# A graph network kernel: in the first layer's piece rounds, turned rows are copied ahead of sums, sums are made two rounds ahead, and some constants are made later

### What is the reference?

```python
def spline_basis(pseudo):                  # [E, 3]
    pos = pseudo * (KS - 1)                # KS = 5
    i0 = clip(floor(pos), 0, KS - 2); frac = pos - i0
    # 8 corners: basis = product of frac or 1 - frac, idx = flat index into K = 125
def spline_conv(x, row, col, basis, idx, W, b):
    z = einsum('ni,kio->nko', x, W).reshape(N * K, Fout)
    msg = einsum('es,eso->eo', basis, z[col[:, None] * K + idx])
    out = segment_sum(msg, row, N); deg = segment_sum(1, row, N)
    return out / maximum(deg, 1)[:, None] + b

h = elu(spline_conv(ones((N, 1)), row, col, basis, idx, stn1_w, stn1_b))   # the first layer
h = elu(spline_conv(h, row, col, basis, idx, stn2_w, stn2_b))
h = elu(h @ stn3_w + stn3_b); t = h @ stn4_w + stn4_b
new_pseudo = clip(pseudo + t[col] - t[row], 0, 1)
out = spline_conv(x, row, col, *spline_basis(new_pseudo), conv_w, conv_b)
result = layernorm(x + out)
```

### Which lines change?

In the piece rounds ScalarE copies the turned rows of a round directly behind its weighed rows and ahead of the next sums, and TensorE turns a round directly behind its weighing and makes the sums of the round after next behind that. The sums of the first two rounds are made and copied before the first weighing. On VectorE the inverse degrees and five cleared tiles, which stood ahead of the first batch of hats, come behind the second `cross`.

```diff
-            t = ch.did(nc.vector.tensor_scalar(g["inv_degree"][:, :], g["deg"][:, :], 1.0, None, ALU.max))
...
-            dve.sem_inc(const_done, 1)
+            def later():
+
+                t = ch.did(nc.vector.tensor_scalar(g["inv_degree"][:, :], g["deg"][:, :], 1.0, None, ALU.max))
+                ch.need(t)
+                ch.did(nc.vector.reciprocal(g["inv_degree"][:, :], g["inv_degree"][:, :]))
+                nc.vector.memset(ovn[:, :], 0.0)
+                nc.vector.memset(g["ovn_i"][:, :], 0.0)
+                nc.vector.memset(g["ov_lo"][:, :], 0.0)
+                nc.vector.memset(g["ov_hi"][:, :], 0.0)
+                ch.need(ch.did(nc.vector.memset(no_x[:, :], 0.0)))
+                dve.sem_inc(const_done, 1)
+
             dve.wait_ge(rec_o_in, 16)
             for m in range(2):
                 make(ch, m * (OB // 2), BASE + m * BATCH, BATCH)
                 for i in range(OB // 2):
                     n = m * (OB // 2) + i
                     cross(n, n % 2, i, OT)
+                    if n == 1:
+                        later()
...
+            add(2, 0, OT, NM)
+            add(3, 1, OT, NM)
+            hold(pe, mini_taken, 1, held["pe"])
             for w in range(ALWAYS):
-                if w + 1 < ALWAYS:
-                    add(2 * w + 2, 0, OT, NM)
-                    add(2 * w + 3, 1, OT, NM)
-                if w > 0:
-                    turn(w - 1, both)
-                else:
-                    hold(pe, mini_taken, 1, held["pe"])
                 weigh(2 * w + 1, w, sums_o[:, w % 2 * 2:w % 2 * 2 + 2], both)
-            turn(ALWAYS - 1, both)
+                turn(w, both)
+                if w + 2 < ALWAYS:
+                    add(2 * w + 4, 0, OT, NM)
+                    add(2 * w + 5, 1, OT, NM)
...
             take_sums(0, 0, 0, NM, sums_o)
             take_sums(1, 1, 1, NM, sums_o)
+            take_sums(2, 0, 2, NM, sums_o)
+            take_sums(3, 1, 3, NM, sums_o)
             for w in range(ALWAYS):
-                if w + 1 < ALWAYS:
+                take_rows(w, 2 * F)
+                take_turned(w, over[:, 2 * w:2 * w + 2, :], 2)
+                if w + 2 < ALWAYS:
                     for u in range(2):
-                        take_sums(2 * w + 2 + u, u, (w + 1) % 2 * 2 + u, NM, sums_o)
-                if w > 0:
-                    take_turned(w - 1, over[:, 2 * w - 2:2 * w, :], 2)
-                take_rows(w, 2 * F)
-            take_turned(ALWAYS - 1, over[:, OB - 2:OB, :], 2)
+                        take_sums(2 * w + 4 + u, u, w % 2 * 2 + u, NM, sums_o)
```

### What does the profiler show before the change?

How to read it: one execution, slowest core, us unless ns; L and a number is a source line. 1 busy time by engine, 2 the same in 40 slices (tenths; PEclk the granted TensorE clock), 3 DMA queues, 4 the chain that set the end, 5 groups by cost and what they waited for, 6 DMA issues and landing times. The chain is left out here.

```text
span 3066.5 us, 71889 instructions
## 1 busy us (share of the span) xinstructions
PE 2088.0 (68%) x24833; PEld 1727.1 (56%) x24833; DVE 1870.6 (61%) x5327; ACT 1186.5 (39%) x1896; POOL 2073.6 (68%) x2135
## 2 busy tenths in 40 slices
PE   4666555555554047477788877778777778988886
PEld 4566555554454034256656655556555657777775
DVE  8888767777774039454454444454445477777775
ACT  3444333433332045232233332233332256666554
POOL 1777777777777733377777777777777537777772
PEclk7555555555555569789999989999989969999998
DMA  2000000000000020232222222222222122222221
GB/s 101 4 3 3 3 3 3 3 3 3 3 3 3 3 52 0 55 48 55 56 55 49 55 47 56 55 54 51 55 46 56 45 41 29 30 26 30 30 28 20
DMA packets 217163, 97.16 MB, mean 32 GB/s; under 512 B 194238, under 2 KB 197668, under 8 KB 216736
## 3 DMA queue, kind: packets, MB, share of 16 engines
q0 software_dynamic: 63904, 47.85, 9.3%
q1 hardware_dynamic: 152824, 44.10, 6.3%
q10 hardware_dynamic: 260, 2.56, 0.2%
HBM read 69.77 MB, written 24.97 MB: 31 GB/s over the span
## 5 line engine op out<-in xcount | busy, mean ns | idle before, releaser
L275 POOL DMA_INDIRECT slots<-record,slot_i x784 | 759.9, 969 | 305.5 <-issue 246.6
L1629 POOL DMA_INDIRECT feattwo<-table,index x800 | 757.4, 947 | 257.8 <-issue 237.9
L1519 PE MATMUL agg_pstwo<-aparttwo,basistwo 128*125 128x256 f32 x1600 | 447.5, 442 | 215.2 <-DVE aparttwo L1348 159.1
L1519 PEld LDWEIGHTS agg_pstwo<-aparttwo,basistwo 128*125 128x125 f32 x1600 | 343.9, 222 | 315.0 <-issue 251.4
L1886 POOL DMA_INDIRECT t_far<-t_nodes,t_index x296 | 359.5, 1215 | 90.3 <-issue 90.3
L535 PE MATMUL lookup<-places,hot_t 128*128 128x75 f32 x1568 | 344.2, 408 | 109.2 <-ACT hot_t L601 109.2
L1348 DVE TENSOR_TENSOR aparttwo<-feattwo,factorstwo 128x1024 f32<-128x1024 f32 x200 | 243.2, 1216 | 273.1 <-DMA feattwo<-table,index 266.6
L535 PEld LDWEIGHTS lookup<-places,hot_t 128*128 128x128 f32 x1568 | 326.3, 315 | 131.5 <-issue 131.5
L1437 ACT COPY aggtwo<-agg_pstwo 125x1024 f32<-125x1024 f32 x200 | 202.4, 1012 | 484.5 <-PE agg_pstwo L1519 484.5
L1537 PE MATMUL rows_pstwo<-aggtwo,wttwo 125*64 125x64 f32 x9728 | 295.2, 222 | 51.7 <-ACT aggtwo L1443 18.6
L1537 PEld LDWEIGHTS rows_pstwo<-aggtwo,wttwo 125*64 125x64 f32 x9728 | 289.5, 138 | 69.5 <-issue 69.2
(11 more groups left out here) (325 smaller groups left out, 3636.1 us busy)
## 6 DMA issues: line engine op xcount, KB each, us to landing
feattwo<-table,index POOLq DMA_INDIRECT x800, 2.5
x_slots<-x_part SPq DMA_DIRECT2D x25, 512.0 KB
apart<-x_slots SPq DMA_DIRECT2D x400, 32.0 KB
slots<-record,slot_i POOLq DMA_INDIRECT x784, 2.1
slots<-zeros SPq DMA_DIRECT2D x1, 5544.0 KB, 21.9
t_far<-t_nodes,t_index POOLq DMA_INDIRECT x296
apart_o<-x_slots SPq DMA_DIRECT2D x208, 8.0 KB
rec<-slots SPq DMA_DIRECT2D x12, 224.0 KB, 2.5
```

The lines of the kernel that those rows point to most:

```text
L275: pool.indirect_dma_start(slots, bass.IndirectOffsetOnAxis(ap=slot_i[:, u, j:j + 1], axis=0), record[:, u, j, :], None).then_inc(sent[u], 16)
L1519: last = nc.tensor.matmul(agg_ps[:K, at, j * NQ * F:(j + 1) * NQ * F], basis[:, i % 2, j, :], apart[:, i % 2, j].rearrange("p q f -> p (q ...
L1629: pool.indirect_dma_start(feat[:, h.feat, j, :], None, table, bass.IndirectOffsetOnAxis(ap=index[:, h.feat, j:j + 1], axis=0)).then_inc(ca ...
```

### What were the times without the change?

| | |
|---|---|
| median of 3 runs | 3066.96 us (3065.79 to 3073.33) |
| the profiled execution | 3068.28 us, span 3066.5 us |
| its granted TensorE clock, mean | 0.772 |
| busy: PE, DVE, ACT, POOL | 68%, 61%, 39%, 68% |
| first layer within the span | from 1079 us to about 1250 us |
| its seven piece rounds | from 1090 us to 1140.8 us |

### What was expected?

The prediction took the chain through ScalarE, not TensorE's arithmetic, to bound the first layer's piece rounds. Five shorter rounds (9.2 us) and moved constants (1.2 us) summed to 10.4 us less, giving 3056.6 us, range 3052.5 to 3060.5.

### What happened to the run time?

Run time stayed within half a per cent, down by 0.33%.

The changed kernel takes 3060.51 us (median of 8 runs, 3055.99 to 3066.24), the kernel before 3071.01 us (median of 8, 3065.79 to 3077.24). The ratio is 0.9967, interval 0.9957 to 0.9977: 0.33% or 10.1 us less, and by the interval between 7 and 13 us less. (The medians themselves lie 10.5 us apart.) The profiled execution after took 3066.24 us, the slowest of its eight, with a mean granted clock of 0.777.

What follows compares the result with a forecast made beforehand.

Steps and rivals of the forecast that it cites:

- The main cause: First layer's piece rounds: turned rows copied ahead of sums cut a round from 7.13 to 5.3 us, 9.2 us over five.
- In line before, side by side after: Piece rounds: 2.4 us of weighing and 3.5 us of copying stand in line; after the change weighing runs beneath the copies.
- The constants: Layer's start on VectorE: 1.23 us of constants move to where VectorE waits for the first sums, saving 1.2 us.
- The last round keeps its 3.9 us: Last piece round, outside the five that have sums to copy: it was to stay at 3.9 us.
- What follows moves as a whole: Behind the piece rounds: first base blocks and table hang on the last turned rows and should move as a whole.
- The way to the other side that the prediction named: Changed TensorE clock or late GpSimd and VectorE operands for the middle batch cost more than saved: some 3071 us; slower, 0.03.

### Why was the prediction right in its mechanism and missed its range by 0.01 us?

- **The main cause, right.** In the kernel before, ScalarE, which takes its work in program order, copied 3.5 us of sums ahead of the turned rows, and TensorE could not weigh again until those were copied; 2.4 us of weighing and 3.5 us of copying followed one another. With the turned rows copied first they overlap: in a round of the changed kernel TensorE weighs from 1111.91 to 1114.31 us, and ScalarE copies sums from 1111.58 to 1115.09. That is what made the kernel 0.33% faster: the five rounds that copy sums fell from 35.47 to 26.22 us, 9.25 us, where 9.2 us had been forecast (5.24 us a round, rounded to 5.3; measured 5.06 to 5.34). With ScalarE's order changed and TensorE's left as before the rounds took 26.01 us and the kernel 0.9965 of its time before; with TensorE's order changed and ScalarE's left as before they took 41.00 us and the kernel 1.0015. The Trainium skill, page "PSUM — Partial Sum Buffer", section "Engine vs sequencer instructions", says that ScalarE's queue is strictly first in, first out. The trace agrees: in the run with only TensorE's order changed the rows were turned by 1108.09 us and copied at 1112.47, behind eight copies of sums.
- **In line before, side by side after, shown.** With half of the copies of piece sums left out, 1.74 us of a round and 8.7 us of five, the five rounds lost 12.5 us in the kernel before and 4.2 us in the changed one. In the changed one it depended on TensorE's clock: rounds whose weighing took 2.40 us got 0.6 and 0.7 us back, since the weighing then ended last, and rounds whose weighing took 1.31 us got 1.8 and 2.0 us back, since there ScalarE's copies are what a round lasts.
- **The constants, right in kind, a little too large.** Forecast were 1.23 us at the start. The first hats came 0.81 us earlier in the changed kernel's trace. The missing part is mostly not the constants': ahead of them, one integer conversion of VectorE (L765) took 1.38 instead of 0.28 us and the integer operation behind it (L768) 0.23 instead of 1.12 us, which together put the first hats 0.35 us later. Between traces that agree in this, moving the constants was worth 1.16 us (5.23 against 6.39 us into the layer) and 1.15 us (5.58 against 6.73). With the constants put back and the rest changed, the kernel stood at 0.9970 of its time before, so the whole time can't show them.
- **The last round keeps its 3.9 us: missed in the changed kernel's trace.** It took 2.74 us, because the weighing in it ran in 1.39 instead of 2.40 us. The mean granted clock from 1126.7 to 1128.2 us was 0.88, so for most of it at the upper of its two levels, 2.4 GHz; before, at 1135 to 1141 us, it was 0.50, the lower one. In this round nothing hides the weighing, so 1.16 us went. The forecast had left the clock out of its sum. The last turned rows came 11.2 us earlier (0.81 + 9.25 + 1.16), not 10.4. This term is not a steady one: with the constants put back, a change that lies ahead of all rounds, the last round took 3.75 us, and with only ScalarE's order changed it took 3.90.
- **What follows moves as a whole: not so in every execution.** With only ScalarE's order changed it did: 10.6 us earlier at the last turned rows, 10.5 us at the layer's result. In the profiled execution of the changed kernel 11.2 us shrank to 7.4 us by the layer's result: 1.4 us because the first pieces' matmuls ran at a clock of 0.50 throughout (5.78 instead of 4.40 us), 1.5 us in the second pair of base blocks (weighing 2.40 instead of 1.31 us, and the four matmuls ahead of it 2.39 instead of 1.96), and 1.1 us in the last weighing (2.37 instead of 1.28 us); the pairs between lost nothing. So TensorE's clock, which the prediction named only as the way to a slower kernel, does act, in both directions. That the change itself brings such losses is not shown: with half of the copies left out of the changed kernel the last round's weighing took 1.31 us and the first pieces' matmuls only 2.98, and the last weighing of the layer took 1.28 us in all six other kernels. The Trainium skill, page "TensorE: Matmul & The Clock Gate", section "What's actually happening", says that the low clock is the resting state and that activity releases it, and that the point of the change differs from run to run. The traces agree in the two levels and in the shifting point: one weighing of 20 matmuls takes 2.40 us and the next 1.31 us in neighbouring rounds of the changed kernel, at 1111.91 and 1116.87 us, and which rounds have the short one differs from trace to trace.
- **The rest of that execution.** Its last convolution, whose code is the same, took 523.9 us from its first to its last sum, against 517.6 us before; in the five experiments it took 520.7 to 527.5 us. Why it varies is open; one execution each doesn't tell whether the change has a part in it.
- **The number.** The forecast was 3056.6 us, range 3052.5 to 3060.5; 3060.51 us was measured, 0.01 us above the range. The step that failed is the base: the forecast gain of 10.4 us was taken from 3066.96 us, the median of three runs, and over eight runs the kernel before stands at 3071.01 us, 4.05 us higher. The gain itself was 10.1 us by the ratio. The range was as wide as doubt about the rounds wanted and left no room for a base that moves. That the gain of the whole kernel lies so near the forecast one is in part luck: its interval reaches from 7 to 13 us. In the one trace the stage gained 11.2 us, since the constants brought 0.4 us less and the last round 1.2 us more than forecast, and what came behind the stage gave some of it back.
- **The way to the other side that the prediction named.** It feared that the operands for the second batch of hats would come too late and cost more than is saved. They did come late, but in the changed kernel TensorE's wait for them, 0.90 us at 1106.85 us, lay beneath ScalarE's copies but for its end: ScalarE then waited 0.21 us for the weighing. It became visible elsewhere, as a round of 6.09 us with half of the copies left out and as one of 6.11 us with only ScalarE's order changed.

### What carries over to other kernels?

Where one in-order engine serves a long independent job and a short one that another engine waits for, put the short one first; here the move of one 0.27 us copy ahead of eight that take 3.5 us was worth 9.25 us in five rounds, and the matching move on TensorE added nothing to it (26.22 us with both, 26.01 us without it) and cost 5.5 us without the other. After such a change look at what the round now ends on: here ScalarE's copies with 0.8 us to spare, so that leaving out 8.7 us of copies brought 4.2 us. A gain of 0.3% has to be read from the stage's own pitches, and its total from many runs of both kernels, since the median of three moved by 4 us; a forecast of an absolute time needs room for that.

### What did the runs show of the hardware that was not expected?

- The same matmuls ran at the one clock or the other from trace to trace. The eight matmuls behind the piece rounds took 4.40 us in the kernel before, 5.78 us in the changed one and 2.98 us in the changed one with half of the copies left out. The weighing of the last piece round took 2.40, 1.39 and 1.31 us in these three, so a fast round is not always paid for behind it.
- Leaving out copies on ScalarE went with a faster TensorE: in the kernel before, with half of the copies, the five weighings took 7.92 instead of 11.65 us, which is nearly all of the 3.8 us by which the gain of 12.5 us exceeds the copies left out.
- Beside GpSimd's clearing of a 128x1280 buffer, one integer operation of VectorE on 128x128 elements took over 1.1 us instead of about 0.25 us in all seven traces, but not the same one: the conversion (1.38 us) in three of them, the operation behind it (1.12 us) in the other four. Each time it ended 0.08 us after the clearing.
